# Cross-attention and routed feed-forward: the sign of the scores, the place of the value tiles and the blocks of the attended product

**Trace summary.** The page is one execution under the profiler, slowest core; times in us unless marked ns, Lnnn a source line. Parts: engine busy times, 40 slices in busy tenths (PEclk is TensorE's granted clock), DMA queues, the critical chain, the costliest instruction groups (busy, mean ns, idle before and its releaser), DMA issues.

```text
span 1765.2 us, 29598 instructions
## 1 busy us (share of the span) xinstructions
PE 1694.6 (96%) x10896; PEld 1537.8 (87%) x10896; DVE 869.5 (49%) x1383; ACT 776.2 (44%) x2064; POOL 453.2 (26%) x516
## 2 busy tenths in 40 slices
PE   7899999999779999999999999999999999999997
PEld 6787888788568999999999999999999999999996
DVE  5677667767633332222245545555454555545441
ACT  4766666666633211111144444444444444444441
POOL 3445445544450040000011112201222220121111
PEclk9999999999889999999999999999999999999999
DMA  6354444434361142222145555545555554555521
GB/s 212 90 139 130 117 130 130 134 113 160 103 222 51 68 75 72 72 72 87 56 156 168 160 155 158 147 143 154 154 160 155 159 144 142 154 154 160 155 42 18
DMA packets 143389, 223.82 MB, mean 127 GB/s; under 512 B 40522, under 2 KB 78398, under 8 KB 143294
## 3 DMA queue, kind: packets, MB, share of 16 engines
q1 hardware_dynamic: 126494, 183.93, 33.5%
q0 software_dynamic: 16800, 38.60, 9.9%
HBM read 170.32 MB, written 45.60 MB: 122 GB/s over the span
## 4 chain that ended last, share of the span: by engine, by line
PE 70%; DVE 1%; ACT 1%; issue 0%; POOL 0%
PE psG L81 8%; PE psG L83 8%; PE psG L82 8%; PE psU L81 8%; PE psU L83 8%; PE psU L82 8%; PE psY L81 7%; PE psY L82 7%; PE psY L83 7%; PE psY L1273 1%; DVE h_lo L88 0%; DVE hg L1458 0%; ACT h_hi L1319 0%; ACT hg L1345 0%; POOL out L1189 0%
## 5 line engine op out<-in xcount | busy, mean ns | idle before, releaser
L1345 ACT ACTIVATE hg<-psG 128x384 f32<-128x384 f32 (+1 forms) x192 | 95.3, 496 | 599.6 <-PE psU L83 599.6
L1458 DVE TENSOR_TENSOR hg<-psU,hg 128x384 f32<-128x384 f32 (+1 forms) x192 | 108.1, 563 | 458.2 <-ACT hg L1345 458.2
L598 ACT ACTIVATE probs<-probs,peak 100x100 f32<-100x100 f32 x512 | 186.0, 365 | 127.5 <-DVE peak L728 127.5
L81 PE MATMUL psY<-dn_hi,h_hi 128*128 128x512 f32 x584 | 229.5, 393 | 1.8 <-DVE h_lo L88 1.8
L83 PE MATMUL psY<-dn_hi,h_lo 128*128 128x512 f32 x584 | 230.6, 395 | 0.0
L82 PE MATMUL psY<-dn_lo,h_hi 128*128 128x512 f32 x584 | 230.1, 394 | 0.0
L1175 POOL DMA_INDIRECT xg<-after_attention_normed,idx_gather x48 | 49.0, 1021 | 549.3 <-PE psY L1273 534.9
L88 DVE TENSOR_TENSOR gu_lo<-gu_raw,gu_hi 128x1024 fp32r<-128x1024 f32 x135 | 165.6, 1226 | 46.1 <-ACT gu_hi L1319 46.1
L88 DVE TENSOR_TENSOR h_lo<-hg,h_hi 128x384 fp32r<-128x384 f32 (+1 forms) x192 | 108.3, 564 | 122.0 <-ACT h_hi L1319 122.0
L1319 ACT ACTIVATE h_hi<-hg 128x384 fp32r<-128x384 f32 (+1 forms) x192 | 101.6, 529 | 128.4 <-DVE hg L1458 128.4
L482 POOL TENSOR_TENSOR probs<-probs,total 100x800 f32<-100x800 f32 x64 | 97.5, 1524 | 215.9 <-DVE total L733 215.9
(11 more groups left out here) (173 smaller groups left out, 3903.3 us busy)
## 6 DMA issues: line engine op xcount, KB each, us to landing
gu_raw<-in_wgu SPq DMA_DIRECT2D x135, 512.0 KB, 4.3
dn_raw<-in_wdn SPq DMA_DIRECT2D x136, 256.0 KB, 3.1
xin<-in_x SPq DMA_DIRECT2D x32, 200.0 KB
xres<-in_x SPq DMA_DIRECT2D x25, 256.0 KB, 3.0
after_attention<-x SPq DMA_DIRECT2D x25, 256.0 KB, 2.3
after_attention_normed<-xn SPq DMA_DIRECT2D x25, 256.0 KB, 2.6
normed_turned_hi<-x2T_hi SPq DMA_DIRECT2D x25, 256.0 KB, 2.7
normed_turned_lo<-x2T_lo SPq DMA_DIRECT2D x25, 256.0 KB, 2.9
```

Of the source, the lines that this page charges most:

```text
L81: nc.tensor.matmul(out, lhs.hi[li], rhs.hi[ri], start=first, stop=False)
L598: last = nc.scalar.activation(scores, scores, ACT.Exp, bias=peak[:, m % 2, h:h + 1], scale=DK ** -0.5, accum_out=total[:, m % 2, h:h + 1])
L1345: nc.scalar.activation(hg[:, f % 2, 0:n], G[f % 2][:, 0:n], ACT.Gelu).then_inc(gelu_done, 1)
L1458: nc.vector.tensor_tensor(hg[:, f % 2, 0:n], U[f % 2][:, 0:n], hg[:, f % 2, 0:n], ALU.mult)\
```

**Timings so far.**

| What | Value |
|---|---|
| median of 3 runs | 1766.93 us (1765.86 to 1767.38) |
| the profiled execution's own time | 1766.76 us |
| its span in the profile | 1765.2 us |
| TensorE matmuls (PE) busy | 1694.6 us (96%) |
| VectorE (DVE) busy | 869.5 us (49%) |
| ScalarE (ACT) busy | 776.2 us (44%) |
| GpSimd (POOL) busy | 453.2 us (26%) |
| TensorE busy from 60 to 460 us, four stretches of 100 us | 92.14, 96.12, 93.92 and 93.93 us |
| granted clock in those stretches | 0.97, 0.96, 0.97 and 0.98 |
| TensorE busy and granted clock, 460 to 500 us | 26.88 us, 0.87 |

**Reference program.**

```python
# x: 32 x 100 x 512 float32; ctx_1024: 32 x 722 x 512; 16 heads of 32; 16 experts of 1024
def attention(Q, K, V, WQ, WK, WV, Wfc, bfc):
    q, k, v = heads(Q @ WQ.T), heads(K @ WK.T), heads(V @ WV.T)
    scores = jnp.einsum('bhqd,bhkd->bhqk', q, k) / jnp.sqrt(jnp.float32(D_K))
    scores = jnp.where(causal, scores, -jnp.inf)
    y = jnp.einsum('bhqk,bhkd->bhqd', jax.nn.softmax(scores, axis=-1), v)
    return merged(y) @ Wfc.T + bfc
x = x + attention(layernorm(x), ctx_1024, ctx_1024, WQ, WK, WV, Wfc, bfc)
x = x + ffn(layernorm(x), ...)   # shared expert + 16 experts, each on its top 12 tokens of every batch
```

**Change tried.** Three things change. The scores are made with the opposite sign (the query weights are centred as mean minus weight, the mask adds +1e30, the maxima become minima, the score scale moves into the reciprocal standard deviation on GpSimd, and the multiply of the maxima on VectorE falls away). In steps without a projection tile the value tile is made in the projection's place, ahead of the first chunk. The attended product is made in one block behind the second chunk instead of in two around it. With these, the orders of ScalarE and VectorE within a step change.

```diff
@@ -41,7 +41,7 @@
 EPS = 1e-5
-NEG = -1e30
+FAR = 1e30
 assert N0 == D and KC * GT >= 2 * KC * P
@@ -458,7 +458,8 @@
                 var = mv1[:, o:o + GB, 1:2]
-                pool.tensor_scalar(var, var, EPS, None, ALU.add).then_inc(ln1_eps, 1)
+                pool.tensor_scalar(var, var, EPS, float(DK), ALU.add, ALU.mult).then_inc(ln1_eps, 1)
                 pool.wait_ge(ln1_eps, g + 1)
@@ -592,11 +593,11 @@
                 if e % 2 == 0:
-                    act.wait_ge(shift_done, 2 * m + e // 2 + 1)
+                    act.wait_ge(peaked, 2 * m + e // 2 + 1)
                 for h in range(e * HC, (e + 1) * HC):
                     last = nc.scalar.activation(scores, scores, ACT.Exp, bias=peak[:, m % 2, h:h + 1],
-                                                scale=DK ** -0.5, accum_out=total[:, m % 2, h:h + 1])
+                                                scale=-1.0, accum_out=total[:, m % 2, h:h + 1])
                 if e % 2:
@@ -630,17 +631,18 @@
                     scale_x2(turned)
                 if has(n):
                     exponentials(n, 0)
+                    exponentials(n, 1)
                 for i in now[0:1]:
                     kq_copy(g + 1, i)
+                if o_tile(n) is None and v_tile(n) is not None:
+                    vt_copy(v_tile(n))
+                if has(n):
+                    exponentials(n, 2)
                 if routed is not None:
                     logits_in(routed)
-                if has(n):
-                    exponentials(n, 1)
                 if turned is not None:
                     x2T_high(turned)
-                if has(n):
-                    exponentials(n, 2)
-                for i in now[1:2]:
+                for i in now[1:]:
                     kq_copy(g + 1, i)
                 if has(n - 1):
                     act.wait_ge(PV_full, n)
@@ -650,10 +652,8 @@
                     exponentials(n, 3)
-                if v_tile(n) is not None:
+                if o_tile(n) is not None and v_tile(n) is not None:
                     vt_copy(v_tile(n))
-                for i in now[2:]:
-                    kq_copy(g + 1, i)
                 if n == B + 2:
@@ -684,7 +684,8 @@
             dve.wait_ge(wq_mean, 1)
-            nc.vector.tensor_tensor(xin[:, :, :], xin[:, :, :], A[:, 0, :].unsqueeze(1).broadcast_to([P, KC, D]),
+            nc.vector.tensor_tensor(xin[:, :, :], A[:, 0, :].unsqueeze(1).broadcast_to([P, KC, D]), xin[:, :, :],
                                     ALU.subtract).then_inc(wq_centred, 1)
@@ -723,9 +725,7 @@
                 dve.wait_ge(masked, 2 * m + h + 1)
-                nc.vector.tensor_reduce(top, scores, AX.X, ALU.max).then_inc(peaked, 1)
-                dve.wait_ge(peaked, 2 * m + h + 1)
-                nc.vector.tensor_scalar(top, top, -DK ** -0.5, None, ALU.mult).then_inc(shift_done, 1)
+                nc.vector.tensor_reduce(top, scores, AX.X, ALU.min).then_inc(peaked, 1)
@@ -761,34 +761,37 @@
                     masks(n, 0)
                 if has(n - 1):
                     invert(n - 1, 1)
+                if has(n):
+                    peaks(n, 0)
+                if has(n - 1):
                     ge(dve, PV_full, n - 1)
                     for c in (0, 1):
                         p_copy(n - 1, c)
                 if has(n):
                     masks(n, 1)
-                    peaks(n, 0)
-                if has(n - 1) and not chunks_of(n):
+                if has(n - 1) and not (chunks_of(n) and (tile is not None or v_tile(n) is not None)):
                     p_copy(n - 1, 2)
                     p_copy(n - 1, 3)
                 if has(n):
                     peaks(n, 1)
                 if tile is not None:
                     residual(tile)
-                    ln2(tile)
-                if has(n - 1) and chunks_of(n):
+                if has(n - 1) and chunks_of(n) and (tile is not None or v_tile(n) is not None):
                     p_copy(n - 1, 2)
                     p_copy(n - 1, 3)
-                if has(n + GB):
-                    ln1(n + GB)
-                if turned is not None:
-                    x2T_low(turned)
                 if has(n):
                     invert(n, 0)
+                if tile is not None:
+                    ln2(tile)
                 if has(n - 1):
                     dve.wait_ge(y_hi, n)
                     for cols, rows in ring_pieces(n - 1):
                         last = low_part(nc.vector, yT.lo[:, :, cols], attended_rows()[:, :, rows], yT.hi[:, :, cols])
                     last.then_inc(y_lo, 1)
+                if turned is not None:
+                    x2T_low(turned)
+                if has(n + GB):
+                    ln1(n + GB)
             for n in range(B + 3):
                 step(n)
@@ -912,7 +915,7 @@
-            def attend(m, chunks):
+            def attend(m):
@@ -920,7 +923,7 @@
                     pe.wait_ge(v_in[tile % 2], v_count(tile))
-                for c in chunks:
+                for c in range(KC):
                     pe.wait_ge(p_done, p_count(m, c))
@@ -928,8 +931,7 @@
                                                 start=True, stop=True, tile_position=(0, DK * j))
-                if KC - 1 in chunks:
-                    last.then_inc(PV_full, 1)
+                last.then_inc(PV_full, 1)
@@ -942,6 +944,12 @@
                     last = product(nc, Dk[:, :], yT, w["o"], (whole, c, out_slot(tile)), (whole, c, whole),
                                    c == 0, c == KC - 1)
                 last.then_inc(O_full, 1)
+            def values_of(n):
+                before = [k for k in range(NT) if last_batch(k) <= n - 2]
+                ge(pe, x2_done, len(before))
+                pe.wait_ge(vt_done, v_tile(n))
+                values(v_tile(n))
             def step(n):
                 g, b = divmod(n, GB)
@@ -954,6 +962,8 @@
                     project(n, tile)
+                elif v_tile(n) is not None:
+                    values_of(n)
                 for i in now[0:1]:
@@ -963,19 +973,12 @@
                     router(n, routed)
                 if turned is not None:
                     x2_turn(turned)
-                if has(n - 1):
-                    attend(n - 1, (0, 1))
-                for i in now[1:2]:
+                for i in now[1:]:
                     kq(g + 1, i)
                 if has(n - 1):
-                    attend(n - 1, (2, 3))
-                if v_tile(n) is not None:
-                    before = [k for k in range(NT) if last_batch(k) <= n - 2]
-                    ge(pe, x2_done, len(before))
-                    pe.wait_ge(vt_done, v_tile(n))
-                    values(v_tile(n))
-                for i in now[2:]:
-                    kq(g + 1, i)
+                    attend(n - 1)
+                if tile is not None and v_tile(n) is not None:
+                    values_of(n)
                 if n == B + 2:
                     router(n, turned)
@@ -1533,7 +1536,7 @@
         "wdn": np.ascontiguousarray(wdn),
-        "mask": np.tile(np.where(np.tril(np.ones((SQ, SQ), bool)), 0.0, NEG).astype(np.float32), (1, HC)),
+        "mask": np.tile(np.where(np.tril(np.ones((SQ, SQ), bool)), 0.0, FAR).astype(np.float32), (1, HC)),
         "row_base": ((np.arange(TT)[None, :] * (P // E) + np.arange(P)[:, None] // E) * SQ).astype(np.float32),
     nc = bacc.Bacc("TRN2", target_bir_lowering=False, num_devices=1)
```

More of the change, by code:

```diff
@@ L183, in attention @@
         v_in = [sem(f"v_in{i}") for i in range(2)]
-        S_full, masked, peaked, shift_done, exped, inverted, normed = (sem(s) for s in
-            ("S_full", "masked", "peaked", "shift_done", "exped", "inverted", "normed"))
+        S_full, masked, peaked, exped, inverted, normed = (sem(s) for s in
+            ("S_full", "masked", "peaked", "exped", "inverted", "normed"))
         PV_full, y_hi, y_lo = sem("PV_full"), sem("y_hi"), sem("y_lo")
```

**Outcome.** Run time went down by 1.4%.

The kernel after takes 1742.36 us (median of 4 runs, 1742.10 to 1743.73) against 1767.16 us before: ratio 0.986, 95% interval 0.9843 to 0.9878, that is 24.8 us less.

What follows compares the result with a forecast made beforehand. TensorE was taken to set the pace through the attention steps, the gain being its idle time and lost clock. Terms -6 + 11 - 4 - 2 - 5 - 3 = -9 us gave 1758 us, range 1745 to 1769.

Steps and rivals of the forecast that it cites:

- drops a small VectorE multiply, which is off TensorE's path: Scores on VectorE: the moved sign removes a small multiply that TensorE does not wait on; no term in the sum.
- early minima and exponentials would leave ScalarE free when the attended product ends: ScalarE and VectorE at the attended product's end: being free should shrink the six yT_lo waits inside the loop.
- the six waits of the loop would shrink to about 1.4 us: TensorE's six waits for yT_lo inside the chunk loop fall to about 1.4 us: minus 4 us.
- four of the fourteen waits would still cost clock: Clock behind waits: five cost 1.6 us each before, 8 us; four of fourteen still cost it: minus 2 us.
- one block saves 5 us: Attended product in one block instead of two: an issue gap of up to 0.27 us saved in 28 steps.
- the value tiles would cost 11 us of bare waits and save 6 us of pT waits: Nine steps without a projection: pT waits of 6.1 us go; eight bare step ends, about 1.4 us each, add 11.
- the last steps would gain 3 us: Last steps: the shorter chain from scores to exponentials gives minus 3 us.

**Why the kernel became faster, and why the forecast fell short.**

The forecast was 1758 us, 9 us less than before; the change took 24.8 us off. The main cause is the multiply that the negated scores take away. It worked on 100x8 values between the maxima and the exponentials. In 43 of its 64 executions it took 0.17 us. In the other 21 it stood for 0.44 to 2.77 us, and each of these ended 0.03 us behind the end of one of GpSimd's operations. ScalarE began its exponentials late and was still in them when the attended product ended (0.94 us late ahead of batch 13). TensorE waited 1.75 to 2.8 us for yT_lo in five of the loop's six steps without a value tile, and 10.3 us of clock were lost behind these five waits. With the negated scores alone ScalarE was 0.17 us late at that place, the six waits were of 1.23 to 1.43 us, 1.7 us of clock were lost, and the kernel took 16.0 us less (ratio 0.9914, 0.9898 to 0.9931). With the same multiply kept but moved to ScalarE, where it never took over 0.21 us, it took 9.7 us less. So most of this gain comes from the multiply's place on VectorE and not from the additional step. That GpSimd is what held it is read from the ends of the 21 long ones; no run left the multiply on VectorE and moved GpSimd's operations away.

The runs do not divide the remaining 8.8 us. One block alone took 7.0 us off and the value tiles' place alone added 3.3 us, so the three parts, each alone, come to 19.7 us of the 24.8. The other 5.1 us appear only in the whole change, and no run says which combination brings them.

The forecast, point by point:

- That the sign "drops a small VectorE multiply, which is off TensorE's path": wrong, and this is the step that failed. It put at nothing what measured 16.0 us alone. VectorE isn't TensorE's bound, but this operation stood in the chain maxima, exponentials, yT_hi, yT_lo, next scores. The row that gave it away was in the trace before (60 to 500 us; busy us, then mean ns): a mean of 605 ns, against a median of 172 ns.

```profile
L728 DVE TENSOR_SCALAR peak<-peak 100x8 f32<-100x8 f32 x60 | 36.3, 605 | 2.1
```

- That early minima and exponentials would leave ScalarE free when the attended product ends: not where the gain came from. With those orders alone ScalarE was ready and the six waits were of 1.23 or 1.36 us, but the kernel was 68.5 us slower, as the multiply was caught behind GpSimd earlier and the pT copies stood behind it (58.2 us of waits for them, where there had been 6.1). With the minima put back late in the kernel after, the time rose by 1.3 us, within the spread of the runs. What the other orders are worth without the multiply wasn't run.
- That the six waits of the loop would shrink to about 1.4 us: right in size (1.23 to 1.36 us, together 7.9 us where there had been 12.9), but partly by luck, as the sign alone brought them to 8.1 us and the forecast had given that nothing. It also put all nine waits of before (18.2 us) down to steps without a value tile; two of them, 0.89 us ahead of batch 2 and 0.38 us ahead of batch 29, stand behind steps that have one.
- That four of the fourteen waits would still cost clock, so that 2 us would be won there: mis-sized. In the loop none did in the kernel after, and 10.3 us came back. This term alone is 8.3 of the 15.8 us by which the forecast fell short. It took the fall to go by the length of a wait, which the rows of the last section do not bear out.
- That one block saves 5 us: too low. It saved 7.0 us alone (0.9948 to 0.9976), 0.27 to 0.36 us in most steps without a wait at their end.
- That the value tiles would cost 11 us of bare waits and save 6 us of pT waits: the direction is right, and both were too high. In the kernel after, six new waits of the loop are 7.8 us together and the one ahead of batch 2 grew by 0.34 us, while the waits for pT fell from 6.1 to 2.5 us. Alone this part cost 3.3 us (ratio 1.0021 to before); what it is worth with the multiply gone wasn't run by itself.
- That the last steps would gain 3 us: from the scores of batch 31 to the end the span fell by 1.0 us (1296.7 to 1295.7 us), and the three steps ahead of it together took as long as before.

The 2.5 us of waits for pT that are left in the kernel after lie in batches 4, 12 and 16. There the masks wait for the reciprocal deviation from GpSimd, as the layer statistics now close VectorE's step, and the pT copies come behind the minima; the first chunk waits 0.44, 1.04 and 1.04 us. With the minima late these three waits were gone. That the order of the statistics is to blame was read from the trace and not tried.

Not settled is what lets the clock fall behind a wait; the rows on it are in the last section.

**What to carry to other kernels.**

Compare the mean of an operation with its least and its median before calling it small. The multiply here, whose longest execution was sixteen times its median, was held up inside its own duration, and ScalarE's list of waits named only the multiply itself. Look at what the neighbour engine does in those microseconds, and take such an operation out of the chain (fold its factor into an earlier scale, or give it to ScalarE) before changing orders around it. Engines that were half idle here (VectorE busy 49%, GpSimd 26%) still held the one that sets the pace.

**What the runs showed of the hardware.**

A tensor_scalar of 100x8 float32 values on VectorE took 0.17 us where GpSimd was idle, and 2.08 and 3.87 us while GpSimd ran tensor operations of 1 to 1.5 us one behind the other; it didn't get in between two of them until one of the later ones ended. In two cases of the kernel before (at 181.66 and 369.54 us) it began just as one GpSimd operation followed another and took 0.17 us all the same. Its longest was 4.57 us in the kernel with the new orders alone. The reduction in front of it took between 971 and 980 ns in all its 64 executions before. The Trainium skill, "SBUF — State Buffer", section "Who interferes with whom", states that tensor_scalar can enter a mode that needs the ports that VectorE shares with GpSimd, that whoever issues first has them for its whole instruction while the other blocks fully, and that tensor_reduce never contends on trn2. The traces agree with this rule in the difference between the two operations: 0.17 to 2.77 us for the one, 0.97 to 0.98 us for the other in the kernel before. They also show the one blocked through several GpSimd instructions in a row.

The length of a wait alone doesn't tell whether TensorE's clock falls to its lower level of 1.2 GHz behind it. With the negated scores alone a wait of 1.43 us was followed by a mean granted clock of 0.66 over 5 us; with the one block alone a wait of 2.34 us, ahead of the scores at 218.26 us, left it at 1.00:

```profile
215.00:220.00 5.00, 2.66 (x74) 2.30 (x74) 2.64 (x7) 5.00 (x24) 2.73 (x5) 1.00 0.36 114
220.00:225.00 5.00, 5.00 (x27) 4.43 (x26) 4.97 (x7) 1.04 (x2) 4.47 (x4) 1.00 0.30 93
```
